# Counting edges by two narrow one-hots in place of one wide one, in a graph network kernel

### What does this kernel compute?

```python
# first network, 6 layers
W = ssp(edge_attr @ mlp_w1[l] + mlp_b1[l]) @ mlp_w2[l] + mlp_b2[l]
W = W * C[:, None]                       # C: cosine cutoff of the edge's length
xf = h @ conv_w1[l]
agg = segment_sum(xf[src] * W, dst, num_segments=N)
h = h + (ssp(agg @ conv_w2[l] + conv_b2[l]) @ lin_w[l] + lin_b[l])
# second network, 3 layers
agg = segment_sum(h[src], dst, num_segments=n)
z = (1.0 + eps[l]) * h + agg
h = maximum(z @ W1[l] + b1[l], 0.0) @ W2[l] + b2[l]
```

### What does the change do?

A source index is split into its low seven bits and its block of 128 (20 blocks). Per tile VectorE now writes a one-hot of the low bits (128 columns) and a one-hot of the pair of block and destination in the window (20 x 32 = 640 columns); edges outside the window get an index that matches no column. TensorE holds the first as its weights and streams the second, in pieces of 512 and 128 columns; the product with ones stays. The sums have the same layout in PSUM as before. Four operations at the start split the indices, and six more operations of 12 columns per iteration form the pair's index.

```diff
-        src_hot = sb("src_hot", [P, 2, NP], bf16)
+        hi_mid = sb("hi_mid", [P, 2, NP], bf16)
+        half_parts = hi_mid[:, :, :].rearrange("p a n -> p (a n)")
+        SRC = 2 * NG * TPG
+        src_low, src_pair = (half_parts[:, i * SRC:(i + 1) * SRC].bitcast(f32) for i in range(2))
+        low_hot = half_parts[:, 2 * SRC:2 * SRC + 2 * LOW].rearrange("p (a n) -> p a n", a=2)
+        pair_hot = half_parts[:, 2 * SRC + 2 * LOW:2 * (SRC + LOW + NB * WIN)].rearrange("p (a n) -> p a n", a=2)
...
-                for b in range(NB + 1):
-                    src_side = src_hot[:, q % 2, b * P:(b + 1) * P] if b < NB else ones_mat[:, :]
-                    mm = pe.matmul(ps_c[:, b * WIN:(b + 1) * WIN], src_side, dst_hot[:, j % 2, t, :],
-                                   start=(t == 0 and b % (512 // WIN) == 0), stop=(t == TPG - 1),
-                                   skip_group_check=True)
-                mm.then_inc(tile_counted[t], 1)
+                for first in range(0, NB * WIN, 512):
+                    end = min(first + 512, NB * WIN)
+                    pe.matmul(ps_c[:, first:end], low_hot[:, q % 2, :], pair_hot[:, q % 2, first:end],
+                              start=(t == 0), stop=(t == TPG - 1), skip_group_check=True)
+                pe.matmul(ps_c[:, NB * WIN:(NB + 1) * WIN], ones_mat[:, :], dst_hot[:, j % 2, t, :],
+                          start=False, stop=(t == TPG - 1), skip_group_check=True).then_inc(tile_counted[t], 1)
...
+            dve.tensor_scalar(src_part, src_all[:, :], LOW - 1, None, ALU.bitwise_and).then_inc(src_split, 1)
...
+            dve.tensor_copy(src_low, src_part).then_inc(src_split, 1)
...
+            dve.tensor_scalar(src_pair, src_part, float(WIN), 1.0, ALU.mult, ALU.add).then_inc(src_split, 1)
...
                 dve.tensor_copy(rel_count[:, :], rel[:, bass.ds(b * BT, BT)]).then_inc(count_slices, 1)
-                dve.tensor_copy(src_count[:, :], src_all[:, bass.ds(b * BT, BT)]).then_inc(count_slices, 1)
-                dve.wait_ge(count_slices, n * 2 + 2)
+                dve.tensor_copy(low_count[:, :], src_low[:, bass.ds(b * BT, BT)]).then_inc(count_slices, 1)
+                dve.tensor_copy(pair_count[:, :], src_pair[:, bass.ds(b * BT, BT)]).then_inc(count_slices, 1)
+                dve.wait_ge(count_slices, n * 8 + 3)
+                dve.tensor_scalar(rel_in, rel_count[:, :], win_now[:, 0:1], None, ALU.subtract).then_inc(count_slices, 1)
...
+                dve.tensor_tensor(pair_count[:, :], pair_count[:, :], inside, ALU.mult).then_inc(count_slices, 1)
+                dve.wait_ge(count_slices, n * 8 + 8)
...
-                dve.tensor_scalar(src_hot[:, q % 2, :], iota[:, :], src_count[:, q:q + 1], None, ALU.is_equal
-                                  ).then_inc(tile_hot[q % TPG], 1)
+                dve.tensor_scalar(low_hot[:, q % 2, :], iota[:, 0:LOW], low_count[:, q:q + 1], None, ALU.is_equal)
+                dve.tensor_scalar(pair_hot[:, q % 2, :], iota[:, 1:NB * WIN + 1], pair_count[:, q:q + 1], None,
+                                  ALU.is_equal).then_inc(tile_hot[q % TPG], 1)
```

More of the change, by code:

```diff
@@ L58 @@
 COUNT_MAX = 255
+LOW = P
 CUTOFF = 10.0
@@ L134, in gnn_program @@
         scratch = counts[:, :, :].rearrange("p b n -> p (b n)").bitcast(f32)
-        dst_i, _, len_raw, len_mask = (scratch[:, i * NG * TPG:(i + 1) * NG * TPG] for i in range(4))
-        dst_i = dst_i.bitcast(i32)
+        dst_i, src_part, len_raw, len_mask = (scratch[:, i * NG * TPG:(i + 1) * NG * TPG] for i in range(4))
+        dst_i, src_part = dst_i.bitcast(i32), src_part.bitcast(i32)
         ends, ends_all, span = (scratch[:, (4 * TPG + 2 * i) * NG:(4 * TPG + min(2 * i + 2, 5)) * NG] for i in range(3))
@@ L149, in gnn_program @@
         rel_count = sb("rel_count", [P, BT])
-        src_count = sb("src_count", [P, BT])
+        low_count = sb("low_count", [P, BT])
+        pair_count = sb("pair_count", [P, BT])
+        in_window = sb("in_window", [P, 3, BT])
         most_edges = sb("most_edges", [P, 1])
@@ L173, in gnn_program @@
         msg_flat = msg[:, :, :].rearrange("p b n -> p (b n)").bitcast(bf16)
-        hi, mid, lo = parts = [src_hot[:, 0, :], src_hot[:, 1, :], msg_flat[:, 0:NP]]
+        hi, mid, lo = parts = [hi_mid[:, 0, :], hi_mid[:, 1, :], msg_flat[:, 0:NP]]
         ps_h, ps_w, ps_a = (psum(name, 2) for name in ("ps_h", "ps_w", "ps_a"))
@@ L192, in gnn_program @@
         attr_in, rows_in = slot_sems("attr_in"), slot_sems("rows_in")
-        src_in, idx_set = sem("src_in"), sem("idx_set")
+        src_in, idx_set, src_split = sem("src_in"), sem("idx_set"), sem("src_split")
         mm1_done, log_done, ssp_done = (slot_sems(s) for s in ("mm1_", "log_", "ssp_"))
@@ L921, in _ @@
             dve.wait_ge(src_in, 16)
+            dve.tensor_scalar(src_part, src_all[:, :], LOW - 1, None, ALU.bitwise_and).then_inc(src_split, 1)
+            dve.wait_ge(src_split, 1)
+            dve.tensor_copy(src_low, src_part).then_inc(src_split, 1)
+            dve.wait_ge(src_split, 2)
+            dve.tensor_scalar(src_part, src_all[:, :], LOW.bit_length() - 1, None, ALU.arith_shift_right
+                              ).then_inc(src_split, 1)
+            dve.wait_ge(src_split, 3)
+            dve.tensor_scalar(src_pair, src_part, float(WIN), 1.0, ALU.mult, ALU.add).then_inc(src_split, 1)
+            dve.wait_ge(src_split, 4)
             dve.wait_ge(plan_in, 16)
@@ L994, in count_slices_now @@
             def count_slices_now(b, n):
+                rel_in, below, inside = (in_window[:, j, :] for j in range(3))
                 dve.tensor_copy(rel_count[:, :], rel[:, bass.ds(b * BT, BT)]).then_inc(count_slices, 1)
-                dve.tensor_copy(src_count[:, :], src_all[:, bass.ds(b * BT, BT)]).then_inc(count_slices, 1)
-                dve.wait_ge(count_slices, n * 2 + 2)
+                dve.tensor_copy(low_count[:, :], src_low[:, bass.ds(b * BT, BT)]).then_inc(count_slices, 1)
+                dve.tensor_copy(pair_count[:, :], src_pair[:, bass.ds(b * BT, BT)]).then_inc(count_slices, 1)
+                dve.wait_ge(count_slices, n * 8 + 3)
+                dve.tensor_scalar(rel_in, rel_count[:, :], win_now[:, 0:1], None, ALU.subtract).then_inc(count_slices, 1)
+                dve.wait_ge(count_slices, n * 8 + 4)
+                dve.tensor_scalar(below, rel_in, float(WIN), None, ALU.is_lt).then_inc(count_slices, 1)
+                dve.tensor_tensor(pair_count[:, :], pair_count[:, :], rel_in, ALU.add).then_inc(count_slices, 1)
+                dve.wait_ge(count_slices, n * 8 + 6)
+                dve.scalar_tensor_tensor(out=inside, in0=rel_in, scalar=0.0, in1=below, op0=ALU.is_ge, op1=ALU.mult
+                                         ).then_inc(count_slices, 1)
+                dve.wait_ge(count_slices, n * 8 + 7)
+                dve.tensor_tensor(pair_count[:, :], pair_count[:, :], inside, ALU.mult).then_inc(count_slices, 1)
+                dve.wait_ge(count_slices, n * 8 + 8)
             def count_hot(uses, q):
```

### Where does the old version spend its time?

The page is one execution under the profiler, slowest core; times in us unless marked ns, Lnnn a source line. Parts: engine busy times, 40 slices in busy tenths (PEclk is TensorE's granted clock), DMA queues, the critical chain, the costliest instruction groups (busy, mean ns, idle before and its releaser), DMA issues.

```text
span 5592.5 us, 99987 instructions
## 1 busy us (share of the span) xinstructions
PE 4617.2 (83%) x32816; PEld 3460.7 (62%) x32817; DVE 2747.9 (49%) x5400; ACT 1959.5 (35%) x3161; POOL 3915.4 (70%) x4045
## 2 busy tenths in 40 slices
PE   7887888888888888888888888788888788888798
PEld 5666666666666666666666666666666666666544
DVE  5545454454555445454444555445554545454512
ACT  4333333333333333333333333333333333333312
POOL 7777776777776777776777777677777677777500
PEclk8778777777777777777777777777777777776799
DMA  4333333333333333333333333333333333333200
GB/s 128 92 94 93 93 94 86 93 93 94 94 91 90 90 94 93 95 95 83 96 92 96 93 96 87 94 92 94 94 94 95 88 92 93 92 96 92 70 2 10
DMA packets 272982, 494.92 MB, mean 88 GB/s; under 512 B 78522, under 2 KB 101380, under 8 KB 272676
## 3 DMA queue, kind: packets, MB, share of 16 engines
q0 software_dynamic: 123840, 253.87, 17.5%
q1 hardware_dynamic: 127164, 228.89, 13.6%
q10 hardware_dynamic: 21928, 11.64, 0.7%
HBM read 483.64 MB, written 10.46 MB: 88 GB/s over the span
## 4 chain that ended last, share of the span: by engine, by line
POOL 65%; issue 27%; PE 5%; DVE 1%; DMA 1%; POOLq 1%; ACT 0%; ACTq 0%; SPq 0%; DVEq 0%
POOL rows L369 64%; PE ps_pair L607 3%; POOL idx L362 1%; PE ps_a L435 0%; PE ps_a L595 0%; DMA node_table<-ex 0%; DMA rows<-node_table,idx 0%; PE ps_w L587 0%; DVE xc L1167 0%; PE ps_h L580 0%; PE ps_w L529 0%; PE ps_pair L535 0%; PE ps_h L565 0%; POOLq L365 0%; POOLq L362 0%
## 5 line engine op out<-in xcount | busy, mean ns | idle before, releaser
L369 POOL DMA_INDIRECT rows<-node_table,idx x3870 | 3869.8, 1000 | 1261.4 <-issue 1130.0
L425 PEld LDWEIGHTS ps_w<-edge_w,hid 128*128 128x128 f32 x7776 | 1375.4, 261 | 1832.3 <-issue 1827.2
L425 PE MATMUL ps_w<-edge_w,hid 128*128 128x128 f32 x7776 | 1498.4, 355 | 888.9 <-ACT ps_w L727 887.0
L727 ACT COPY ps_w<-seed_rows 128x512 f32<-128x512 f32 x972 | 572.8, 589 | 2810.1 <-DVE msg L982 2810.1
L490 PE MATMUL ps_h<-attr_buf,edge_w 112*128 112x512 f32 x1944 | 1479.9, 854 | 13.5 <-DVE hid L1069 13.5
L1069 DVE SCALAR_TENSOR_TENSOR hid<-xc,ps_h 128x512 f32<-128x512 f32 x972 | 668.1, 687 | 1352.7 <-ACT xc L750 1344.2
L435 PEld LDWEIGHTS ps_a<-onehot,msg 128*128 128x128 f32 x7776 | 1279.4, 249 | 9.1 <-DVE msg L982 7.7
L435 PE MATMUL ps_a<-onehot,msg 128*128 128x32 f32 x7776 | 1253.2, 314 | 7.4 <-DVE msg L982 7.1
L982 DVE TENSOR_TENSOR msg<-ps_w,rows 128x512 f32<-128x512 f32 x972 | 671.2, 690 | 877.2 <-DMA rows<-node_table,idx 875.1
L750 ACT ACTIVATE xc<-xc,half_col 128x512 f32<-128x512 f32 x972 | 701.5, 722 | 31.5
L748 ACT ACTIVATE xc<-ps_h 128x512 f32<-128x512 f32 x972 | 576.2, 593 | 312.1 <-PE ps_h L490 285.2
(11 more groups left out here) (129 smaller groups left out, 1073.6 us busy)
## 6 DMA issues: line engine op xcount, KB each, us to landing
attr_buf<-in_attr SPq DMA_DIRECT2D x972, 224.0 KB
rows<-node_table,idx POOLq DMA_INDIRECT x3870
node_table<-ex ACTq DMA_DIRECT2D x30, 256.0 KB, 2.4
hT<-in_xT SPq DMA_DIRECT2D x1, 1280.0 KB, 7.1
node_table<-rows ACTq DMA_DIRECT2D x5, 256.0 KB, 2.2
attr_buf<-in_xT SPq DMA_DIRECT2D x1, 1280.0 KB, 5.3
node_w<-in_node_w ACTq DMA_DIRECT2D x6, 193.0 KB, 3.2
out<-rows ACTq DMA_DIRECT2D x4, 256.0 KB
```

What stands on the lines that cost most here:

```text
L369: pool.indirect_dma_start(out=rows[:, u % S, t * F:(t + 1) * F], out_offset=None, in_=table_d[half][:, :], in_offset=bass.IndirectOffsetOn ...
L425: mm = pe.matmul(ps_w[u % 2][:, t * F:(t + 1) * F], hid[:, u % 3, t * P:(t + 1) * P], edge_w[:, EW_W2:EW_W2 + F], start=False, stop=(t == ...
L727: act.copy(ps_w[v % 2][:, :], seed_rows[:, :]).then_inc(seeded[v % S], 1)
```

### How long did it take before?

| what | value |
|---|---|
| median of 3 runs | 5601.67 us (5593.53 to 5605.16) |
| the profiled execution's own time, its span | 5594.33 us, 5592.5 us |
| busy: TensorE, VectorE, ScalarE, GpSimd | 83%, 49%, 35%, 70% |
| chain that ended last: GpSimd's gathers, issue, TensorE | 64%, 27%, 5% |
| gathers: first and last start | 21.4 us, 5271.3 us |
| duration of a gather's instruction: least, median, longest | 940, 944, 1706 ns |
| idle time before gathers put down to issue | 1130.0 us, 3,708 times |
| mean granted clock of TensorE | 0.753 of full speed |

### What was predicted before the run?

The prediction took GpSimd's gathers to bound the edge stage. Of 217 us of stretching, 89 or 178 us were to go; it took 160 from 5601.67 us and predicted 5440 us, range 5400 to 5510.

### What happened to the run time?

Change in run time: -3.3%.

The changed kernel takes 5411.34 us (5408.27 to 5413.25, 4 runs) where the kernel before took 5597.6 us (5587.92 to 5605.16) beside it: a ratio of 0.9668 with a 95% interval of 0.9651 to 0.9685, 186 us less. The profiled execution took 5413.25 us, with a span of 5411.4 us.

A forecast was written before the change was run, and what follows sets the result against it.

The forecast's parts named there:

- GpSimd's setting up of gathers: Edge stage: GpSimd's gathers bound it, following each other with only the usual 0.3 us of issue between them.
- The stretching: Edge-stage gathers: mean 1.000 us against 0.944 us undisturbed, 3,870 x 0.056 = 217 us, laid to the wide one-hot.
- VectorE's time: Gathers beside the one-hots: if stretching goes only with time VectorE spends in them, 59% stays and 89 us go.
- the square of the one-hot's length: Gathers beside the one-hots: if each waits to the end of what it meets, 18% stays and 178 us go.
- The six added operations per iteration: Edge iterations: six added 12-column operations, with four at the start, cost VectorE little and GpSimd hardly anything.
- the weight loads saved: TensorE's count products: 18 of 21 weight loads per tile go, off the path.
- The way to a slower kernel: TensorE's clock could stay low: three products of 5.86 us per group, about 6,020 us; chance of slower 0.04.

### Why was the prediction right?

The forecast was 5440 us, 5400 to 5510, with 160 us off; the kernel takes 5411.34 us, 186 us less than before.

- The prediction held that GpSimd's setting up of gathers is the bottleneck, and that the change acts on it through VectorE's wide one-hot, not through the work that it saves. That held. The main cause of the gain is that the wide one-hot of 2,560 columns (0.887 us, 648 times) no longer makes gathers wait: their busy time fell from 3869.8 to 3695.6 us, 174.2 us, with the same median of 944 ns and the same idle time. With the wide one-hot kept and only TensorE's work changed the kernel took 5588.53 us (0.9991 of the kernel before); with TensorE's 21 weight loads per tile put back in the changed kernel it took 5416.98 us. Cutting the old one-hot into four instructions of 640 columns, and nothing else, gave 5416.88 us.
- The stretching, the gathers' time above 944 ns each, was sized at 217 us, of which 89 us were to go if it followed VectorE's time and 178 us if it followed the square of the one-hot's length; 160 was taken between them. 174 us went. The term that was off is the weight given to VectorE's time, which has no part in it: with VectorE 1,184 us busier, in the slower form of the same comparison that also writes a sum, the kernel took 5415.37 us.
- That the square came within 4 us is luck. The new one-hots were estimated at 0.19 and 0.33 us and are 0.261 and 0.403 us in the mean; by the square these lengths leave 29% of the stretching, not 18%, and only about 153 us go. Against that, the square takes a gather to wait for all that it meets, as if it began anew when the one-hot ends. In the trace of the kernel before a gather that starts into a running one-hot ends about 0.82 us behind it, which is near that, but one in whose first 0.45 us a one-hot starts ends only 0.12 us behind it, so short instructions vanish in the gather's own 0.944 us. With the old one-hot cut into four pieces of 640 columns 49 us of stretching were left, with two of 1,280 there were 90 us, and VectorE was busier in both.
- The prediction put all 217 us down to the wide one-hot. 196 us stood in gathers that met one, and 20 us in others, which the change left as they were (22 us after). So 90% of the part that the change could reach went.
- The six added operations per iteration, the four at the start and the weight loads saved were put at next to nothing. The gathers' idle time did not move (1261.4 and 1261.3 us), and a share of TensorE's could not be told from the scatter (3 us between two kernels on one chip that differ in that alone). Some 12 us of the 186 stand outside the gathers' busy time (186.3 - 174.2): 4.8 of them behind the start of the last gather (321.2 us before, 316.4 after), 2.7 in the waits for the node table, and the rest in the difference between single executions and medians. Their cause was not settled.
- The way to a slower kernel, TensorE's clock staying at its low level for want of work and its three products of 5.86 us per group then setting the pace, did not come, since the time fell: the mean granted clock was 0.777 of full speed after 0.753, and TensorE was busy 81% of the span after 83%.

### What carries over to other kernels?

When GpSimd sets up gathers all the time and is the bottleneck, read the tail of its instruction's duration, not only the mean (944 ns in the median, 1,000 in the mean, 1,706 at most), and look at what VectorE runs when a long one starts. A long VectorE instruction can cost there although VectorE is half idle, and then cutting it, or giving it a slower form that lets the gathers through, can be worth as much as writing 768 columns in place of 2,560: the old kernel with its one-hot in four pieces took 5416.88 us, with the slow accumulating form (the same comparison, which also writes the sum of what it makes) 5415.37 us, and the changed kernel 5411.34 us. The fastest version here has both, narrow one-hots in the accumulating form: 5401.05 us. Beside the changed kernel on one chip it was 14 us faster (5409.55 us for 5423.72).

### What did the runs show of the hardware?

- The hold depends on the form of VectorE's instruction and on where its inputs lie, and not on how busy VectorE is. A gather that starts while the plain comparison of a tensor with a scalar (0.887 us for 2,560 columns) or the comparison of two tensors in SBUF (2.82 us) runs ends about 0.82 us behind it; two such gathers took 1.37 and 3.40 us. Through the accumulating form, 2.87 us with one tensor read, and through the addition of the counts, 0.85 us with one of its two inputs in PSUM, a gather takes its 0.94 us. The Trainium skill, page "SBUF — State Buffer", section "Who interferes with whom", says: "A DVE instruction with at most one SBUF input, outside the 2-port perf modes, does not contend with GpSimd", and it names two inputs in SBUF as a case that does against a GpSimd instruction which reads SBUF, as a gather reads its indices here. These traces agree on both. That the plain comparison runs in a 2-port mode is not shown by a row; its 0.35 ns a column, for 1.12 in the accumulating form, is what speaks for a faster mode.
- The two forms that hold a gather differ. With the plain comparison a gather waits also when the instruction starts in the gather's first 0.45 us (all 52 such gathers at whose start none of the smaller one-hots was being written, by 337 ns in the mean); with the comparison of two tensors it does not (67 such gathers, none by more than 30 ns).
- The same section of the Trainium skill says that whichever of the two starts first has the shared way for its whole instruction. Here a gather does not have it for the whole of its time: in the kernel before, wide one-hots that started 0 to 0.4 us into a gather took their usual 0.88 us and the gather grew, while the 13 that started 0.5 to 0.6 us into it took 1.005 us in the mean, and those that started 0.7 us or more into it 0.88 us again. The measurement decides: by these rows a gather keeps VectorE waiting only in a middle part of its time.
- A wait of this kind shows under no releaser. The idle time before gathers stayed at 1130 us "issue" in all runs; the wait stands inside the gather's own busy time, and the chain of waits calls it GpSimd's work.
